# A recommendation tower on one core: another order for the first and last tile on TensorE, pick ids loaded later, one more tile of rows by SyncE

### What does this kernel compute?

```python
e = stack([tbl_f[ids[:, f]] for f in range(27)], axis=1)      # 2048 x 27 x 128
inter = einsum('bfd,bgd->bfg', e, e)[:, TRIU_I, TRIU_J]       # 2048 x 351
h = concatenate([e.reshape(B, -1), inter, dense_ctx], axis=1) # 2048 x 3823
h = maximum(h @ W_top1 + b_top1, 0.0)                         # 512
h = maximum(h @ W_top2 + b_top2, 0.0)                         # 256
y = h @ W_top3
```

### What does the change do?

1. The first pick ids go from ScalarE's queue, ahead of everything, to SyncE's queue, just ahead of the first picked table (after the eighth pair of weight blocks).
2. In the first tile TensorE transposes the sixth chunk after the products of the fifth chunk, and no longer after those of the fourth.
3. In the last tile the transposes of the last two chunks, the transposes of h1 and the second layer of the tile before stand one behind the other; then the sixth chunk's features alternate with the four blocks of products; the picks are multiplied last. ScalarE and VectorE take the halves of h1 earlier to match.
4. SyncE fetches the side rows of tile 15 too, so GpSimd issues one gather less.

The other tiles keep their order on TensorE; the loop is only written in another way.

```diff
-SIDE_TILES = [3, 5, 7, 9, 11, 13]
+SIDE_TILES = [3, 5, 7, 9, 11, 13, 15]
...
+            def load_first_pick_ids():
+                sp.dma_start(pick_ids_sb[1][:, :], pick_ids[1, 0].partition_broadcast(P)).then_inc(pick_ids_loaded[1], 16)
+
...
                 load_weights(j)
                 if j == TABLE_AFTER:
+                    load_first_pick_ids()
                     load_table(1)
...
             def load_pick_ids(pair, k):
-                if pair >= 1:
-
-                    act.wait_ge(hot_ready, hots_before(pair) * HOT_BLOCKS)
+
+                act.wait_ge(hot_ready, hots_before(pair) * HOT_BLOCKS)
...
                 if n == 0:
-                    load_pick_ids(0, 1)
                     split_weights(0)
                     split_weights(1)
+                last_tile = n == TILES - 1
                 for q in range(NQ):
-                    if prev is not None and q == NQ - 1:
+                    if prev is not None and q == NQ - 1 and not last_tile:
                         h1_hi(prev, n)
                     embedding_hi(tile, q)
                     if prev is not None and q == 4:
                         extras_hi(prev, n)
-                    if prev is not None and q == 5:
+                        if last_tile:
+                            relu1(prev, n)
+                            h1_hi(prev, n)
+                    if prev is not None and q == 5 and not last_tile:
                         relu1(prev, n)
...
+                last_tile = n == TILES - 1
                 for q in range(NQ - 1):
+                    if last_tile and q == NQ - 2:
+                        h1_lo(prev, n)
...
-                if prev is not None:
+                if prev is not None and not last_tile:
                     h1_lo(prev, n)
...
             def last_chunks(tile, prev, n):
 
-                multiply_rows(tile, NQ - 2, end=1)
-                products(tile, 0)
-                products(tile, 1)
+                multiply_rows(tile, NQ - 4)
+                multiply_extras(prev, n)
+                multiply_rows(tile, NQ - 3)
+                transpose_h1(prev, n)
+                transpose_rows(tile, NQ - 2)
+                transpose_rows(tile, NQ - 1)
                 second_layer(prev, n)
-                products(tile, 2)
-                products(tile, 3)
-                multiply_rows(tile, NQ - 2, first=1)
+                for burst in range(BURSTS):
+                    multiply_rows(tile, NQ - 2, first=burst, end=burst + 1)
+                    products(tile, burst)
                 multiply_rows(tile, NQ - 1)
+                multiply_picks(tile)
...
-                following = tile_of(n + 1)
-                for q in range(NQ if n < TILES - 1 else NQ - 2):
+                for q in range(NQ - 2 if n < TILES - 1 else NQ - 4):
                     multiply_rows(tile, q)
-                    for pair, k, part, count in hots_in(tile, q):
+                    hots = hots_in(tile, q)
+                    if n == 0 and q == NQ - 3:
+
+                        transpose_rows(tile, NQ - 2)
+                    for pair, k, part, count in hots:
                         pick_rows(pair, k, part, count)
...
-                    if q >= NQ - 2:
-                        products(tile, q - (NQ - 2))
-                        transpose_rows(following, q - (NQ - 2))
-                    else:
-                        if n == TILES - 1 and q == NQ - 3:
-
-                            multiply_picks(tile)
+                    if n > 0 or q != NQ - 4:
                         transpose_rows(tile, q + 2)
...
                 if n == TILES - 1:
                     last_chunks(tile, prev, n)
+                    return
+                following = tile_of(n + 1)
+                multiply_rows(tile, NQ - 2)
+                for pair, k, part, count in hots_in(tile, NQ - 2):
+                    pick_rows(pair, k, part, count)
+                if prev is not None:
+                    second_layer(prev, n)
+                products(tile, 0)
+                transpose_rows(following, 0)
+                multiply_rows(tile, NQ - 1)
+                multiply_picks(tile)
+                products(tile, 1)
+                transpose_rows(following, 1)
```

More of the change, by code:

```diff
@@ L805, in step @@
                     transpose_rows(tile, 1)
-                following = tile_of(n + 1)
-                for q in range(NQ if n < TILES - 1 else NQ - 2):
+                for q in range(NQ - 2 if n < TILES - 1 else NQ - 4):
                     multiply_rows(tile, q)
-                    for pair, k, part, count in hots_in(tile, q):
+                    hots = hots_in(tile, q)
+                    if n == 0 and q == NQ - 3:
+                        transpose_rows(tile, NQ - 2)
+                    for pair, k, part, count in hots:
                         pick_rows(pair, k, part, count)
-                    if q == NQ - 1:
-                        multiply_picks(tile)
                     if prev is not None:
@@ L819, in step @@
                             multiply_extras(prev, n)
-                        if q == 5:
-                            second_layer(prev, n)
-                    if q >= NQ - 2:
-                        products(tile, q - (NQ - 2))
-                        transpose_rows(following, q - (NQ - 2))
-                    else:
-                        if n == TILES - 1 and q == NQ - 3:
-                            multiply_picks(tile)
+                    if n > 0 or q != NQ - 4:
                         transpose_rows(tile, q + 2)
```

### Where does the old version spend its time?

How to read it: one execution, slowest core, us unless ns; L and a number is a source line. 1 busy time by engine, 2 the same in 40 slices (tenths; PEclk the granted TensorE clock), 3 DMA queues, 4 the chain that set the end, 5 groups by cost and what they waited for, 6 DMA issues and landing times.

```text
span 535.9 us, 16901 instructions
## 1 busy us (share of the span) xinstructions
PE 504.4 (94%) x6440; PEld 414.2 (77%) x6440; DVE 264.1 (49%) x524; ACT 120.5 (22%) x215; POOL 381.7 (71%) x409
## 2 busy tenths in 40 slices
PE   0688999999999999999999999999999999999985
PEld 0566887778878888888888888788887888888874
DVE  2686644546354463536535452544636265354431
ACT  3894221211112111111211111121112112111111
POOL 5777777777777777777777777777777777777700
PEclk9999999999999999999999999999999999999999
DMA  7786232222222222222222223222232222222100
GB/s 265 234 263 196 54 76 56 53 57 57 62 58 56 53 56 77 56 54 57 56 63 57 57 54 74 57 56 54 57 76 54 56 57 53 53 55 57 51 7 2
DMA packets 19676, 39.47 MB, mean 74 GB/s; under 512 B 8038, under 2 KB 10860, under 8 KB 19596
## 3 DMA queue, kind: packets, MB, share of 16 engines
q0 software_dynamic: 12864, 26.37, 18.7%
q1 hardware_dynamic: 5004, 10.45, 5.9%
q10 hardware_dynamic: 1728, 1.57, 1.6%
HBM read 38.36 MB, written 0.01 MB: 72 GB/s over the span
## 4 chain that ended last, share of the span: by engine, by line
PE 81%; POOL 11%; issue 4%; DMA 3%; ACT 0%; DVE 0%; POOLq 0%; DVEq 0%
PE acc L657 18%; PE acc L661 18%; PE acc L658 18%; POOL rows L351 11%; PE trans L653 9%; PE gram L726 8%; DMA rows<-table,ids_sb 2%; PE picks L675 2%; PE picks L676 2%; PE misc L657 1%; PE misc L764 1%; PE misc L661 1%; PE misc L658 1%; PE misc L742 1%; DMA ids_sb<-ids 1%
## 5 line engine op out<-in xcount | busy, mean ns | idle before, releaser
L351 POOL DMA_INDIRECT rows<-table,ids_sb x402 | 380.9, 948 | 125.8 <-issue 120.4
L657 PE MATMUL acc<-w_hi,emb_hi 128*128 128x512 f32 x408 | 172.4, 423 | 0.0
L533 DVE TENSOR_TENSOR emb_lo<-trans,emb_hi 128x512 fp32r<-128x512 f32 (+2 forms) x112 | 71.8, 641 | 188.4 <-ACT emb_hi L402 188.4
L658 PE MATMUL acc<-w_lo,emb_hi 128*128 128x512 f32 x408 | 161.9, 397 | 2.0 <-issue 2.0
L661 PE MATMUL acc<-w_hi,emb_lo 128*128 128x512 f32 x408 | 162.3, 398 | 0.0
L402 ACT CAST emb_hi<-trans 128x512 fp32r<-128x512 f32 (+2 forms) x112 | 61.5, 550 | 338.7 <-PE trans L653 331.4
L661 PEld LDWEIGHTS acc<-w_hi,emb_lo 128*128 128x128 f32 x408 | 77.3, 189 | 19.1
L658 PEld LDWEIGHTS acc<-w_lo,emb_hi 128*128 128x128 f32 x408 | 77.9, 191 | 16.1 <-issue 2.4
L653 PE MATMUL trans<-ident,rows 128*128 128x128 f32 x402 | 66.6, 286 | 23.5 <-DMA rows<-table,ids_sb 22.9
L657 PEld LDWEIGHTS acc<-w_hi,emb_hi 128*128 128x128 f32 x408 | 77.7, 190 | 13.5
L524 DVE COPY embT<-trans 128x512 f32<-128x512 f32 (+2 forms) x112 | 72.6, 648 | 12.5 <-PE trans L653 12.5
(11 more groups left out here) (63 smaller groups left out, 341.3 us busy)
## 6 DMA issues: line engine op xcount, KB each, us to landing
side_rows<-table SPq DMA_DIRECT2D x768, 0.5 KB
w_raw<-weights SPq DMA_DIRECT2D x16, 512.0 KB, 4.9
rows<-table,ids_sb POOLq DMA_INDIRECT x402
pick_ids_sb<-pick_ids ACTq DMA_DIRECT2D x12, 128.0 KB, 3.6
table_raw<-picked SPq DMA_DIRECT2D x2, 512.0 KB, 6.9
ids_sb<-ids SPq DMA_DIRECT2D x1, 195.0 KB, 4.1
b_sb<-b SPq DMA_DIRECT2D x1, 128.0 KB, 5.5
w_sb<-w SPq DMA_DIRECT2D x1, 128.0 KB, 6.6
```

The source lines that it names most:

```text
L351: nc.gpsimd.indirect_dma_start(rows[:, f, :], None, tables[f], bass.IndirectOffsetOnAxis(ap=ids_sb[:, tile.t * GATHERS + f:tile.t * GATHER ...
L533: nc.vector.tensor_tensor(emb_lo[b][:, :width], trans[b][:, :width], emb_hi[b][:, :width].bitcast(F32), ALU.subtract).then_inc(lo_ready, 1)
L657: nc.tensor.matmul(into, hi, weight_hi, start=first, stop=False)
L658: nc.tensor.matmul(into, hi, weight_lo, start=False, stop=False)
```

### How long did it take before?

| what | value |
| --- | --- |
| median of 3 runs | 540.9 us (538.77 to 541.46) |
| the profiled execution's own time | 537.51 us |
| its span in the profile | 535.9 us |
| mean granted clock of TensorE | 0.997 of full speed |
| TensorE busy | 504.4 us (94%) |
| GpSimd busy | 381.7 us (71%), 402 gathers of 948 ns |
| VectorE busy | 264.1 us (49%) |
| ScalarE busy | 120.5 us (22%) |
| TensorE's waits for gathered rows | 22.9 us in 10 waits, the longest 13.5 us at the start |

### What was predicted before the run?

TensorE was taken to bound the kernel, busy 504.4 of 535.9 us. Terms 0.3 + 1.0 - 0.5 - 0.1 gave 0.7 us gained; predicted 540.0 us, range 537.3 to 542.2; faster 0.2, same 0.7, slower 0.1.

### What happened to the run time?

New time over old: 0.9952, so close to no change.

| what | before | after |
| --- | --- | --- |
| median of 10 runs each | 540.02 us (536.65 to 541.46) | 536.87 us (534.24 to 538.18) |
| ratio of times | | 0.9952 (95% interval 0.9931 to 0.9974) |
| the profiled execution's own time | 537.51 us | 536.62 us |
| its span | 535.9 us | 534.8 us |

The kernel became faster, by 0.48% or 2.6 us of 540; the interval reaches from 1.4 to 3.7 us. Single executions of one kernel scatter by some 4 us, and the two profiled ones lie only 0.9 us apart. So the traces show here where each stretch stands, and the ratio says what it is worth.

The account below looks back on a forecast made before the run.

Parts of the forecast that it names:

- the term that turned out largest: Start of the kernel: pick ids taken out may let first ids and weights land a little sooner, 0.3 us gained.
- 0 us from the new order: First tile: sixth chunk's 1.24 us wait goes, but TensorE waits longer for the second tile's rows; 0 us gained.
- A stall of 2.05 us: Last tile, after four blocks of products: read as TensorE lacking fetched instructions; half remains, 1.0 us gained.
- The wait for the halves of h1: Last tile, second layer: halves take 0.64 + 0.69 us, covered by about 0.8 us of transposes; 0.5 us lost.
- the wait for VectorE's copies: Last tile, after the last block: about 2.3 us, of which nine matmuls cover 2.2 us; 0.1 us lost.
- The gather dropped in the last tile: Last tile: the dropped gather was not waited for, so no gain was counted.
- The named danger, a lower clock: Before the second tile: longer wait lowers TensorE's clock and the stall stays, about 543.8 us; slower given 0.1.

### Why was the prediction right in its range and wrong in its cause?

**The main cause.** The change is 0.48% faster (ratio 0.9952, 0.9931 to 0.9974; 2.6 us) because the first pick ids, 128 KB, no longer start together with the first gather ids, 13 KB. Those land 1.9 us after their issue instead of 4.1 us, GpSimd's first gather starts at 2.94 us instead of 5.15 us, and the end follows that start, because TensorE waits for gathered rows, for the last time at 129.54 us before and (but for 0.38 us at 240 us) at 127.91 us after. With the pick ids moved alone the kernel took 0.9958 of the time before; with everything else of the change but not the pick ids 0.9994; with the pick ids left on their old queue and only held until the first ids had landed, 0.9942.

**The time and the range.** A gain of 0.7 us was added up; from 540.9 us that gives 540.2 us, and the 540.0 us that was stated instead has no reason given. The range was 537.3 to 542.2 us. The ratio puts 540.9 us at 538.3 us: within 0.5% only just, and nearly four times the gain that was added up. It lies inside the range by the range's width and not by the sum: the term that turned out largest stood in it at 0.3 us.

**The step that failed: what the pick ids are worth.** The prediction allowed 0.3 us for them and gave no row for it; moved alone they gave 2.3 us (interval 1.3 to 3.3). The row was in the trace before. GpSimd's timeline there:

```profile
5.15 1.10 POOL L351 DMA_INDIRECT rows<-table,ids_sb  x1 [3.57 <-DMA ids_sb<-ids]
6.56 0.94 POOL L351 DMA_INDIRECT rows<-table,ids_sb  x1 [0.30 <-issue]
```

GpSimd is 71% busy by the page of the profile, but this leaves out 0.30 us of issue behind each gather. In truth it issues one each 1.25 us, from the first at 5.15 us to the last at 507.42 us: 401 steps in 502.3 us, without room to catch up. What delays the first gather delays those behind it, and single long gathers (up to 1.94 us in the traces) add to that. The prediction passed this by: it named a wait of 1.93 us for rows of the second tile, and then stated that nothing in the new order on TensorE brings these rows forward, though their chain led through 29 gathers, one each 1.25 us, straight back to the ids, which the change does bring forward. In the trace of the new kernel those rows were there before TensorE came for them, at 45.85 us instead of 49.19 us; with the pick ids moved alone TensorE still waited 2.44 us for them, but only until 47.68 us. That TensorE bounds the kernel, from which the prediction set out, held from about 130 us on: from the chunk at which TensorE last waited in the kernel before to the end of the span all eight traces have 406.3 to 407.8 us. When TensorE came there, between 127.9 and 134.3 us, was decided ahead of it, in the main by its waits for gathers.

The DMA lines of the first 6 us show the collision; the kernel before, then the kernel after (queue: packets, MB, share of 16 engines; issues: KB each, median us to landing):

```profile
q1 hardware_dynamic: 473, 0.92, 44.6%
q10 hardware_dynamic: 144, 0.13, 12.7%
...
ids_sb<-ids SPq DMA_DIRECT2D x1, 13.0 KB, 4.1
```

```profile
q1 hardware_dynamic: 508, 1.05, 60.3%
...
ids_sb<-ids SPq DMA_DIRECT2D x1, 13.0 KB, 1.9
```

Before, ScalarE's queue (q10) moves the pick ids in the same microseconds in which SyncE's queue (q1) moves the ids. The Trainium skill, page "DMA: Bandwidth & Descriptors", section "Issuing engines are not separate DMA queues", says that transfers started by different engines run on the same 16 DMA engines and interleave. The traces agree, in that the queue did not matter but the moment did: in the three traces with the pick ids at the very start the first gather began at 5.15, 5.19 and 5.25 us, in the three in which only the pick ids had been moved or held, or the whole change made, at 2.83, 2.83 and 2.94 us.

**First tile: 0 us from the new order, right as far as it was measured.** It was said that TensorE would only arrive earlier and wait longer for the second tile's rows. With the new orders but the old pick ids, the wait of 1.24 us for the sixth chunk's rows went and the one for the second tile's rows grew from 1.93 to 2.26 us, and the time stayed (0.9994). The first tile's order was not tried by itself.

**Last tile: right within the measurement, its terms less so.** A stall of 2.05 us behind four blocks of tiny matmuls was to shrink to half; it fell to 0.27 us, and in the two other kernels with the new order to 0.44 us and to none. The wait for the halves of h1 was forecast as 0.5 us and is 0.86 us (of the 0.64 + 0.69 us in that term the 0.64 us was VectorE's idle time; ScalarE's half took 0.59 us, so little hangs on it); the wait for VectorE's copies as 0.1 us and is 0.23 us. Left out of the sum was what the alternation costs: three matmuls and a block of 64 products take 1.56 us (516.43 to 517.99), against some 1.3 us by the parts before (three matmuls at 0.23 us, and 128 products in 1.20 us), or 0.8 us over the three blocks that follow. The sum of the forecast was 0.4 us gained, with the last tile's order alone the last stretch, from the low pass of the extras of the tile before to VectorE's last instruction, took 24.0 us in the trace instead of 24.4 us, and the time showed no difference (1.0000, 0.9983 to 1.0016). That the stall goes when larger matmuls stand between the blocks is shown; that it is a lack of fetched instructions is not. The traces fit it: a packet of some 16 KB on the queue that the profile calls instruction moved at 520.4 us, and the stall ended at 523.12 us; in all five traces with the old order such a packet moved 2.4 to 3.0 us before the end of the stall. For which engine it was, no trace shows.

The stall had a second price that the trace of the kernel before doesn't show. In three of the five traces with the old order TensorE's granted clock fell behind the stall (to a mean of 0.55 over 3.3 us in one, mostly the lower of its levels of 1.2 and 2.4 GHz), and the last stretch took 25.1 to 26.4 us; in the other two, after stalls of 2.05 and 2.04 us, the clock stayed at 1.00. In the three traces with the new order it stayed at 1.00. Removing this was not worth more than 0.9 us on the median, by the interval of the last tile alone.

**The gather dropped in the last tile: not tried by itself.** TensorE waited for no gather there before or after; with it, both orders and the old pick ids the time is unchanged (0.9994).

**The named danger, a lower clock, didn't decide.** The danger was a longer wait before the second tile, with a time of 543.8 us that was worked out from no row. The wait did come with the new orders and the old pick ids: behind it, at 48.67 us, four transposes took 0.98 us, and the granted clock was 0.55 from 48.6 to 52.4 us, mostly the lower of the levels of 1.2 and 2.4 GHz; yet the time was 0.9994. In the new kernel there was no wait at that place, but one of 2.92 us at 28.10 us, with a granted clock of 0.53 over the 2.9 us behind it and transposes of 1.12 us instead of 0.66 us. It cost about 1.3 us (2.91 us for these transposes and five matmuls, against 1.66 us at 27.59 us with the pick ids moved alone). TensorE waited 1.6 us for rows between 90 and 150 us, so this cost need not have reached the end; that is argued, not shown.

### What carries over to other kernels?

Look for an engine that never pauses, even if it isn't the busiest by the page of the profile: add the issue time to the busy time of its row, and if the sum leaves no gap for as long as another engine waits for what it delivers, a delay of its first instruction is handed on to that engine. Here that was so for the first 130 us of 536, and nothing behind them made the loss good. Then hold back every transfer that isn't needed at once until the one that this engine waits for has landed; here one wait did it. An order that took one wait away was worth nothing here, where the next wait was set by the same slow stream.

### What did the runs show of the hardware that was not expected?

A broadcast of 128 KB from another queue delayed a transfer of 13 KB by 2.2 us, though 128 KB at the 265 GB/s that the profile's page before shows for its first slice would take 0.5 us. From 1.5 to 3.5 us that rate wasn't reached: all transfers together moved 101 GB/s in the kernel before and 154 GB/s in the new one. Why the broadcast cost so much stays open; no run here changed its form or size.

A second surprise is how fully the start carries through a kernel whose TensorE is 94% busy: starts from 2.83 to 8.72 us moved the end by 5.6 us of 5.9 us. The gathers need to hold TensorE back only in the first 130 us for that.

A third is that single gathers of 128 rows took up to 1.94 us instead of 0.94 us, at changing places from trace to trace; in one execution two of them lost 1.9 us of a lead of 2.3 us.
